# A sparse transformer block on one core: both result rows added by transfers from GpSimd's queue, four consecutive tokens to a partition

## The chip, the cores and the metric

The kernel runs on one core of a Trainium2 chip. The core has five engines with a queue each: TensorE (PE; PEld is its loading of weights), VectorE (DVE), ScalarE (ACT), GpSimd (POOL) and SyncE (SP, which here only issues transfers). Each works through its instructions in order; between engines there are semaphores. The metric is device microseconds (us) of one execution, lower is better.

## What is computed

One block over x of 4 x 1024 tokens of 128 values: attention of 16 heads with a layer norm ahead of and behind it, then a mixture of eight experts, of which each token uses two, and a shared expert that all tokens use:

```python
x = x + layernorm(attention(layernorm(x)))

xn = layernorm(xf) * ln_scale + ln_bias
probs = softmax(xn @ gate_w.T)
tk_probs, tk_idx = top_k(probs, 2)
w = tk_probs / (sum(tk_probs) + EPS), placed at the picked experts
out = swiglu(xf, sWg, sWu, sWd)                       # the shared part
for e in range(8):
    out = out + w[:, e:e+1] * swiglu(xf, Wg[e], Wu[e], Wd[e])

x = x + layernorm(out)
```

Here `xf` is layernorm(x), `swiglu(x, g, u, d)` is `silu(x @ g) * (x @ u) @ d`, and the layer norms have no factors of their own except where written.

## The kernel before

Everything is cut into eight chunks of 512 tokens (`CHUNKS`, `CT`). A chunk lies on the 128 partitions as four rows of 128 values each (`NT` = 4), so `[P, NT, E]`. Before the change, row t of partition p is token 128 t + p of the chunk. The order of the work on each engine is written out by hand, with `wait_ge` on semaphores.

Attention takes most of the time. Beside it, chunk by chunk, TensorE turns the attention's output (`turn_at`), projects it (`project`, which loads slices of `x1T` as weights against `wo`), and VectorE adds it to rows of x that SyncE loads (`load_chunk`). A gate then ranks each token's two experts, and GpSimd scatters each token's row twice to DRAM, sorted by expert, with its weight and its number: `row_ids` writes the number 4096 k + token with an iota, k being the pick (0 or 1).

Then the experts work on tiles of 128 sorted rows. For each tile GpSimd scatters the weighted results (`send_rows`) to `y_d` in DRAM, at the row given by the number that came with them. So `y_d` holds for each pick k the rows of all tokens in order. Meanwhile the shared part goes to `shared[:, c]`; `sh_kept` counts the chunks of it that ScalarE has copied out.

The end works chunk by chunk:

- SyncE waits until all scatters have landed (`y_sent`), then issues `get_y` 16 times: for each chunk and each pick a 256 KB gather from `y_d` to `y_in`. After them it issues the stores of the output (`store`), each behind `yo_ok`.
- VectorE's loop over c: add `y_in` of pick 0 and pick 1 to `shared` (waits on `y_got`), shift of chunk c - 1, statistics of chunk c (`out_stats`: mean and variance, then epsilon added), and the output row of chunk c - 2 (`out_row`).
- GpSimd takes the power -0.5 of each chunk's variances (`out_root`, waits on `ln2`). It is here called the root. The shift of a chunk waits on it (`rstd2_ok`).
- ScalarE normalises the chunk with shift and root to `yn`; VectorE's `out_row` adds `x_mid`, and SyncE stores it.

Of the kernel before, what the change touches and what calls it, by code (L numbers as in the profile page):

```python
# [21 lines left out]
ALU = mybir.AluOpType  # L22
# [3 lines left out]
P = 128  # L26
B, S, E = 4, 1024, 128
# [7 lines left out]
CT = 512  # L35
NT = CT // P
CHUNKS = B * S // CT
# [10 lines left out]
DMA = 16  # L48
TOKENS = B * S
# [6 lines left out]
COL_W, COL_ID = P, P + 1  # L56
# [10 lines left out]
def wait(eng, sem, value):  # L67

    if not isinstance(value, int) or value > 0:
        eng.wait_ge(sem, value)  # L70
# [90 lines left out]
NP = TILES // 2  # L161
# [61 lines left out]
def block_kernel(nc, x_d, wq_d, wqs_d, bq_d, wk_d, wks_d, bk_d, wkv_d, bkv_d, wv_d, bv_d, wo_d, bo_d,  # L223
# [7 lines left out]
    xf_d = nc.dram_tensor("xf_turned", (CHUNKS, P, CT), F32, kind="Internal").ap()  # L231
    y_d = nc.dram_tensor("expert_rows", (PICKS + TILES * P, P), F32, kind="Internal").ap()
    x_v = x_d.rearrange("b (h t p) e -> b h p t e", h=2, p=P)
    out_v = out_d.rearrange("b (h t p) e -> b h p t e", h=2, p=P)

    with ExitStack() as top:
        ps = top.enter_context(nc.psum_tensor("ps", [P, 8, CT], F32))
        psw = ps[:, :, :].rearrange("p b n -> p (b n)")

        def sb(stack, name, shape, dt=F32):  # L240
            return stack.enter_context(nc.sbuf_tensor(name, shape, dt))

        def sem(stack, name):
            return stack.enter_context(nc.semaphore(name))
# [5 lines left out]
        wo = sb(top, "wo", [P, E])  # L250
# [91 lines left out]
        with ExitStack() as one:  # L342
# [16 lines left out]
            turned = sb(one, "turned", [P, 2, CT])  # L359
# [268 lines left out]
        x_rows = sb(top, "x_rows", [P, 2, NT, E])  # L628
        x1T = sb(top, "attn_turned", [P, 2, CT])
# [5 lines left out]
        def xs(q):  # L635

            return xs_last if q == PAIRS - 1 else xs_early
# [26 lines left out]
        at_in = [sem(top, f"at_in{p}") for p in range(2)]  # L664
# [39 lines left out]
        v = nc.vector  # L704

        def load_chunk(sp, c):
            wait(sp, mid_ok, c - 1)
            wait(sp, normed[1], c - 1)
            wait(sp, mid_out[c % 2], DMA * (c // 2))
            sp.dma_start(x_rows[:, c % 2], x_v[c // 2, c % 2]).then_inc(at_in[c % 2], DMA)  # L710

        def store_mid(sp, c):
            sp.wait_ge(mid_ok, c + 1)
# [10 lines left out]
        def scattered(q):  # L724

            return DMA * 2 * PAIR_T * q
# [8 lines left out]
        def row_ids(pool, q):  # L735
            if q < PAIRS - 1:
                wait(pool, sent, scattered(q))
            for c in range(2):
                nc.gpsimd.iota(xs(q)[:, c, :, :, COL_ID], [[TOKENS, 2], [P, NT]], base=CT * (2 * q + c), channel_multiplier=1,
                               allow_small_or_imprecise_dtypes=True).then_inc(ids_ok, 1)  # L740

        def root(pool, k, c):
# [209 lines left out]
        def project(pe, c, bank):  # L952
            if c == 0:
                pe.wait_ge(set_up, 8)
            nc.tensor.matmul(ps[:, bank].rearrange("p (t e) -> p t e", e=E), ones_r[:],
                             bo2[:].unsqueeze(1).to_broadcast([P, NT, E]), start=True, stop=False)
            pe.wait_ge(at_kept, c + 1)
            for t in range(NT):
                last = nc.tensor.matmul(ps[:, bank, t * P:(t + 1) * P], x1T[:, c % 2, t * P:(t + 1) * P], wo[:],
                                        start=False, stop=t == NT - 1)  # L960
            last.then_inc(projected, 1)

# [31 lines left out]
        with ExitStack() as two:  # L994
# [22 lines left out]
            TILE_RING = 9  # L1017
# [4 lines left out]
            shared = sb(two, "shared", [P, CHUNKS, NT, E])  # L1022
# [3 lines left out]
            x_words = expT[:].rearrange("p r h n -> p (r h n)")  # L1026
            xt = x_words[:, 0:TILE_RING * 2 * XW].rearrange("p (r i w) -> p r i w", r=TILE_RING, w=XW)
            yt = x_words[:, TILE_RING * 2 * XW:TILE_RING * 2 * (XW + E)].rearrange("p (r i e) -> p r i e", r=TILE_RING, e=E)
            y_in = x_words[:, 0:2 * CHUNKS * CT].rearrange("p (c k t e) -> p c k t e", c=CHUNKS, k=2, e=E)
            empty = sb(two, "empty", [P, XW])  # L1030
            x_hi = sb(two, "rows_hi", [P, 2, CT], F32R)
            x_lo = sb(two, "rows_lo", [P, 2, CT], F32R)
# [32 lines left out]
            sh_kept = sem(two, "sh_kept")  # L1065
# [18 lines left out]
            y_sent = [sem(two, f"y_sent{r}") for r in range(TILE_RING)]  # L1084

            y_got = [sem(two, f"y_got{k}_{c}") for k in range(2) for c in range(CHUNKS)]
            z_ok = sem(two, "z_ok")
            yo_ok = sem(two, "yo_ok")
            y_out = [sem(two, f"y_out{p}") for p in range(2)]

# [16 lines left out]
            def y_sent_until(r, q):  # L1107

                return DMA * 2 * ((q - r) // TILE_RING + 1)

            def get_y(eng, c, k):
                rows = slice(TOKENS * k + CT * c, TOKENS * k + CT * (c + 1))
                eng.dma_start(y_in[:, c, k], y_d[rows].rearrange("(t p) e -> p t e", p=P)).then_inc(y_got[CHUNKS * k + c], DMA)

            def store(sp, c):
                sp.wait_ge(yo_ok, c + 1)
# [35 lines left out]
            def _(sp):  # L1152
# [21 lines left out]
                def side(g, slot):  # L1174
                    q, r = side_pair(g), g % NG
                    if q < 0:
                        return
                    if (r, slot) == (0, 24):
                        for c in (2 * q, 2 * q + 1):
                            load_chunk(sp, c)  # L1180
                    if (r, slot) == (2, 8):
                        for c in (2 * q, 2 * q + 1):
                            store_mid(sp, c)
                    if (r, slot) == (2, 34):
                        for c in (2 * q, 2 * q + 1):
                            copy_rows(sp, c)
                    if (r, slot) == (3, 4):
                        for c in (2 * q, 2 * q + 1):
                            store_xf(sp, c)

                for g in range(G):
# [3 lines left out]
                    for slot in range(GH * NS):  # L1195
                        side(g, slot)
                        for p, _, at, kind, gg, which, n in items:
                            if at == slot and kind == "neg":
                                sp.wait_ge(wide_used, n + 1)
                                place_neg(gg)  # L1200
                load_chunk(sp, A)
                load_chunk(sp, Z)
                sp.wait_ge(lo_ok, 2)
                for i in range(2):
                    rows = slice(P * i, P * (i + 1))
# [54 lines left out]
                    if q - FIRST_P < CHUNKS:  # L1260
                        get_mid(q - FIRST_P)

                for r in range(TILE_RING):
                    sp.wait_ge(y_sent[r], y_sent_until(r, NP - TILE_RING + r))
                for c in range(CHUNKS):
                    for k in range(2):
                        get_y(sp, c, k)
                for c in range(CHUNKS):
                    store(sp, c)
                for p in range(2):  # L1270
# [3 lines left out]
            def _(pool):  # L1274
# [15 lines left out]
                def rows_sent(q, first, n):  # L1290

                    for i in range(first, first + n):
                        scatter(pool, q, i // PAIR_T, i % PAIR_T)
# [39 lines left out]
                def out_root(c):  # L1333
                    pool.wait_ge(ln2, 4 * c + 3)
                    nc.gpsimd.tensor_tensor(rstd2[:, c], ve2[:, c], neghalf[:], ALU.pow).then_inc(rstd2_ok, 1)
# [17 lines left out]
                for q in range(NP):  # L1353
                    send_rows(q)
                    lo = each_time * (q - first)
                    if 0 <= lo < 2 * PAIR_T:
                        rows_sent(LAST, lo, min(each_time, 2 * PAIR_T - lo))

                for c in range(CHUNKS):
                    out_root(c)  # L1360

# [133 lines left out]
            def _(dve):  # L1495
# [159 lines left out]
                def out_stats(c):  # L1655
                    for t in range(NT):
                        last = v.bn_stats(st2[:, c, t], shared[:, c, t])
                    last.then_inc(ln2, 1)
                    dve.wait_ge(ln2, 4 * c + 1)
                    for t in range(NT):  # L1660
                        last = v.bn_aggr(mv2[:, c, t], st2[:, c, t])
                    last.then_inc(ln2, 1)
                    dve.wait_ge(ln2, 4 * c + 2)
                    v.tensor_scalar_add(ve2[:, c], mv2[:, c, :, 1], EPS).then_inc(ln2, 1)

                def out_shift(c):
                    dve.wait_ge(rstd2_ok, c + 1)
                    v.scalar_tensor_tensor(nb2[:, c], mv2[:, c, :, 0], -1.0, rstd2[:, c], ALU.mult, ALU.mult).then_inc(ln2, 1)
# [141 lines left out]
                def out_row(c):  # L1810
                    dve.wait_ge(normed2, c + 1)
                    dve.wait_ge(mid_back, DMA * CHUNKS)
                    wait(dve, y_out[c % 2], DMA * (c // 2))
                    v.tensor_tensor(yo[:, c % 2], yn[:, c % 2], x_mid[:, c], ALU.add).then_inc(yo_ok, 1)

                for c in range(CHUNKS + 2):
                    if c < CHUNKS:
                        dve.wait_ge(sh_kept, c + 1)
                        for k in range(2):
                            dve.wait_ge(y_got[CHUNKS * k + c], DMA)  # L1820
                            wait(dve, z_ok, (2 * c + 1) * k)
                            v.tensor_tensor(shared[:, c], shared[:, c], y_in[:, c, k], ALU.add).then_inc(z_ok, 1)
                    if 1 <= c <= CHUNKS:
                        out_shift(c - 1)
                    if c < CHUNKS:
                        dve.wait_ge(z_ok, 2 * c + 2)
                        out_stats(c)
                    if c >= 2:
                        out_row(c - 2)
# [302 lines left out]
```

## Time and profile before

| | us |
|---|---|
| median of 3 runs | 811.84 |
| lowest and highest of them | 809.58, 814.57 |
| the profiled execution | 808.48 |
| its span, first to last instruction | 806.7 |

| engine | busy us | share of the span |
|---|---|---|
| PE | 665.7 | 83% |
| DVE | 613.0 | 76% |
| ACT | 501.9 | 62% |
| POOL | 323.3 | 40% |

The shares are means over the whole span, over stages with different limits; a change in one stage has to be read from that stage. The rows in the section below come from one profiled execution. "L1335" is line 1335 of the kernel before. A row of an instruction gives its start, its duration and the idle time of its engine ahead of it with what ended it. SPq and POOLq are the queues that issue transfers; what they show is issuing, not moving data.

### The profile page before, as it was taken

How to read it: one execution, taken by the hardware profiler on the slowest of the kernel's cores; microseconds unless marked ns; L12 is line 12 of the kernel's file. 1: busy time of each engine (PE TensorE's matmuls, PEld its weight loads, DVE VectorE, ACT ScalarE, POOL GpSimd, SP SyncE). 2: the span in 40 equal slices, each digit the busy share in tenths (PEclk: the TensorE clock that was granted, in tenths of full speed). 3: DMA queues.
4: the chain of work that ended last, by engine and by line, in shares of the span. 5: the costliest groups of instructions: out<-in, count | busy, mean ns of one | idle time of the engine just before them, and what ended most of it. 6: DMA issues, size and time to landing. Idle time of an engine off the chain costs nothing.

```text
span 806.7 us, 17218 instructions
## 1 busy us (share of the span) xinstructions
PE 665.7 (83%) x6081; PEld 322.2 (40%) x6112; DVE 613.0 (76%) x1264; ACT 501.9 (62%) x1048; POOL 323.3 (40%) x437
## 2 busy tenths in 40 slices
PE   5777368999989889889889899888888889899930
PEld 2333022333334324234324334323256677678730
DVE  6989758888887897987897987987526575556477
ACT  3655036787767877677768677778666444344434
POOL 3775111122212223173433163533462147776533
PEclk9999579999999999999999999999799999999975
DMA  6446461120131131250221331202614023363183
GB/s 156 134 149 174 120 166 19 50 50 22 32 76 33 20 76 50 54 110 17 56 75 29 74 75 41 65 29 74 190 35 113 27 67 78 96 193 93 44 226 94
DMA packets 88784, 66.18 MB, mean 82 GB/s; under 512 B 27727, under 2 KB 75248, under 8 KB 88702
## 3 DMA queue, kind: packets, MB, share of 16 engines
q1 hardware_dynamic: 80076, 54.24, 26.4%
q0 software_dynamic: 4352, 8.99, 3.4%
q10 hardware_dynamic: 4274, 1.87, 0.9%
q8 instruction: 50, 0.82, 0.4%
q14 instruction: 32, 0.26, 0.1%
HBM read 38.11 MB, written 24.46 MB: 78 GB/s over the span
## 4 chain that ended last, share of the span: by engine, by line
PE 42%; DVE 22%; ACT 7%; issue 7%; POOL 5%; DMA 3%; SPq 2%; POOLq 0%; ACTq 0%; DVEq 0%
DVE block_max L327 12%; PE ps L1916 11%; PE ps L1943 8%; PE ps L312 5%; ACT expT L1408 4%; PE ps L2023 3%; PE ps L319 3%; POOL sorted_rows L756 2%; PE ps L1893 2%; SPq L1161 2%; DMA q_space<-negT 2%; POOL expert_rows L1342 2%; DVE stats L812 1%; PE ps L2004 1%; PE ps L1981 1%
## 5 line engine op out<-in xcount | busy, mean ns | idle before, releaser
L1408 ACT ACTIVATE expT<-ps 128x512 f32<-128x512 f32 (+1 forms) x640 | 325.3, 557 | 134.0 <-PE ps L1943 128.8
L327 DVE TENSOR_REDUCE block_max<-ps 128x8 f32<-128x1024 f32 x288 | 340.1, 1218 | 57.6 <-PE ps L312 38.7
L1916 PE MATMUL ps<-expT,vr 128*9 128x256 f32 (+1 forms) x2560 | 182.0, 366 | 16.7 <-ACT x_in L1368 15.1
L1943 PE MATMUL ps<-q_space,k_space 64*128 64x512 bf16 (+3 forms) x768 | 165.6, 336 | 10.5 <-DMA q_space<-negT 6.7
L312 PE MATMUL ps<-k_space,q_space 64*128 64x128 bf16 (+3 forms) x1152 | 132.9, 281 | 34.3 <-DVE block_max L327 24.4
L1327 POOL TENSOR_SCALAR_AFFINE_SELECT expT<-expT 128x512 f32<-128x512 f32 x128 | 83.0, 660 | 194.8 <-ACT expT L1408 194.7
L1943 PEld LDWEIGHTS ps<-q_space,k_space 64*128 64x128 bf16 x768 | 46.2, 94 | 153.3 <-ACT expT L1408 102.2
L1342 POOL DMA_INDIRECT expert_rows<-expT,tile_to x72 | 69.4, 964 | 56.0 <-ACT expT L1443 38.7
L1916 PEld LDWEIGHTS ps<-expT,vr 128*9 128x9 f32 x2560 | 42.3, 89 | 98.7 <-issue 47.8
L312 PEld LDWEIGHTS ps<-k_space,q_space 64*128 64x128 bf16 x1152 | 49.9, 96 | 73.7 <-DVE block_max L327 58.2
L1280 POOL TENSOR_SCALAR negs<-block_max 128x32 bf16<-128x32 f32 x16 | 4.7, 294 | 133.2 <-DVE block_max L1517 133.2
L756 POOL DMA_INDIRECT sorted_rows<-rows,places x48 | 46.9, 978 | 15.0 <-issue 12.3
L1435 ACT ACTIVATE k_space<-ps 128x512 f32<-128x512 f32 x36 | 21.5, 597 | 46.3 <-PE ps L2006 46.3
L2023 PE MATMUL ps<-w_gu,k_space 128*128 x288 | 41.4, 287 | 4.4 <-DVE k_space L1706 4.4
L1699 DVE TENSOR_TENSOR k_space<-k_space,ps 128x512 f32<-128x512 f32 x36 | 24.7, 687 | 24.8 <-ACT k_space L1435 18.9
L1706 DVE COPY k_space<-ps 128x512 f32<-128x512 f32 x36 | 24.9, 691 | 24.6 <-PE ps L2012 24.5
L2023 PEld LDWEIGHTS ps<-w_gu,k_space 128*128 128x128 f32 x288 | 34.9, 191 | 11.6 <-issue 11.6
L319 PE MATMUL ps<-later,identb 128*128 128x512 bf16 x97 | 33.6, 403 | 5.2 <-issue 5.2
L1443 ACT ACTIVATE expT<-ps,expT 128x128 f32<-128x128 f32 x72 | 22.5, 364 | 23.6 <-PE ps L2023 22.7
L2004 PE MATMUL ps<-w_hi,tile_hi 128*128 x72 | 34.4, 477 | 2.0 <-DVE k_space L1699 1.0
L2006 PE MATMUL ps<-w_hi,tile_lo 128*128 x72 | 28.5, 395 | 0.0
L2005 PE MATMUL ps<-w_lo,tile_hi 128*128 x72 | 28.4, 395 | 0.0
(228 smaller groups left out, 920.6 us busy)
## 6 DMA issues: line engine op xcount, KB each, us to landing
expT<-sorted_rows SPq DMA_DIRECT2D x72, 65.0 KB, 2.0
expT<-expert_rows SPq DMA_DIRECT2D x16, 256.0 KB, 5.5
q_parts<-parts SPq DMA_DIRECT2D x24, 128.0 KB, 2.3
k_parts<-parts SPq DMA_DIRECT2D x24, 128.0 KB, 2.3
q_space<-q_parts SPq DMA_DIRECT2D x32, 96.0 KB
k_space<-k_parts SPq DMA_DIRECT2D x32, 96.0 KB
v_ones<-v_st SPq DMA_DIRECT2D x8, 288.0 KB, 3.1
vr<-v_ones SPq DMA_DIRECT2D x16, 144.0 KB
```

The source lines that it names most:

```text
L312: last = nc.tensor.matmul(ps[:, 2 * odd + e, P * at:P * (at + n)], head_rows(qr, g, 2 * f + e, slice(qi * P, (qi + 1) * P)), head_rows(kr, ...
L319: last = nc.tensor.matmul(ps[:, 2 * odd + e], identb[:], later[:].rearrange("p n k -> p (n k)"), start=False, stop=True, skip_group_check= ...
L327: nc.vector.reduce_max(bm[:, g % 2, 2 * f:2 * f + 2, at:at + 4], ps[:, 2 * odd:2 * odd + 2].rearrange("p h (n k) -> p h n k", k=P), AX_X). ...
L756: nc.gpsimd.indirect_dma_start(out=xs_d, out_offset=bass.IndirectOffsetOnAxis(ap=pos[:, q, k, t:t + 1], axis=0), in_=xs(q)[:, t // NT, k, ...
L1327: nc.gpsimd.affine_select(out=tile, in_=tile, compare_op=ALU.is_ge, fill=0.0, base=0, pattern=[[0, GH], [1, P]], channel_multiplier=-1).th ...
L1342: nc.gpsimd.indirect_dma_start(out=y_d, out_offset=bass.IndirectOffsetOnAxis(ap=to[:, r, i:i + 1], axis=0), in_=yt[:, r, i], in_offset=Non ...
L1408: act.activation(expT[:, (NS * g + s) % PTN, hh, 0:width], ps[:, B_S + n % S_RING, 0:width], ACT.Exp, scale=SCALE).then_inc(exp_ok, 1)
L1916: last = nc.tensor.matmul(ps[32 * hh:32 * hh + VW, B_O, at:at + n], vr[:, g % RING, kt, hh * VW:(hh + 1) * VW], expT[:, (NS * g + s) % PTN ...
L1943: last = nc.tensor.matmul(ps[:, B_S + n % S_RING, col:col + m], head_rows(kr, g, hh, slice(kt * P, (kt + 1) * P)), head_rows(qr, g, hh, sl ...
L2004: nc.tensor.matmul(out, hi, wide_hi[:, bass.ds(at, 2 * INTER)], start=True, stop=False)
L2006: nc.tensor.matmul(out, lo, wide_hi[:, bass.ds(at, 2 * INTER)], start=False, stop=True).then_inc(gu_ok, 1)
L2023: last = nc.tensor.matmul(out, hT[:, q % 2, INTER * i + P * f:INTER * i + P * (f + 1)], wide_down[:, bass.ds(at + P * f, P)], start=f == 0 ...
```

## The change

The two result rows of each token are no longer gathered into `y_in` and added by VectorE. Instead GpSimd issues 16 transfers that read the rows from `y_d` and add them in place onto `shared[:, c]` (`accum_op=ALU.add`): first pick 0 of all eight chunks, each behind its `sh_kept`, then pick 1 of all eight, each behind the landing (`y_got`) of pick 0's. They stand on GpSimd between its last scatter and its first root. VectorE's statistics of a chunk wait for the second landing. SyncE keeps the stores alone.

The tokens of a chunk are laid out anew from the middle of the kernel on: row t of partition p is now token 4 p + t. So a partition's four rows are consecutive in DRAM (2 KB in one piece rather than four of 512 B) in the load of x, in the reading of `y_d` and in the store. The attention's output still comes in the old order, so `project` picks its weights with a step of four, and the numbers of `row_ids` follow.

```diff
+    x_q = x_d.rearrange("b (h p t) e -> b h p t e", h=2, p=P)
-    out_v = out_d.rearrange("b (h t p) e -> b h p t e", h=2, p=P)
+    out_v = out_d.rearrange("b (h p t) e -> b h p t e", h=2, p=P)
...
-            sp.dma_start(x_rows[:, c % 2], x_v[c // 2, c % 2]).then_inc(at_in[c % 2], DMA)
+            sp.dma_start(x_rows[:, c % 2], x_q[c // 2, c % 2]).then_inc(at_in[c % 2], DMA)
...
-                nc.gpsimd.iota(xs(q)[:, c, :, :, COL_ID], [[TOKENS, 2], [P, NT]], base=CT * (2 * q + c), channel_multiplier=1,
+                nc.gpsimd.iota(xs(q)[:, c, :, :, COL_ID], [[TOKENS, 2], [1, NT]], base=CT * (2 * q + c), channel_multiplier=NT,
...
+            turned = x1T[:, c % 2].rearrange("p (n t) -> p t n", t=NT)
             for t in range(NT):
-                last = nc.tensor.matmul(ps[:, bank, t * P:(t + 1) * P], x1T[:, c % 2, t * P:(t + 1) * P], wo[:],
+                last = nc.tensor.matmul(ps[:, bank, t * P:(t + 1) * P], turned[:, t], wo[:],
...
-            def get_y(eng, c, k):
+            def add_y(pool, c, k):
                 rows = slice(TOKENS * k + CT * c, TOKENS * k + CT * (c + 1))
-                eng.dma_start(y_in[:, c, k], y_d[rows].rearrange("(t p) e -> p t e", p=P)).then_inc(y_got[CHUNKS * k + c], DMA)
+                if k == 0:
+                    pool.wait_ge(sh_kept, c + 1)
+                else:
+                    pool.wait_ge(y_got[c], DMA)
+                pool.dma_start(shared[:, c], y_d[rows].rearrange("(p t) e -> p t e", p=P),
+                               accum_op=ALU.add).then_inc(y_got[CHUNKS * k + c], DMA)
...
-                for r in range(TILE_RING):
-                    sp.wait_ge(y_sent[r], y_sent_until(r, NP - TILE_RING + r))
-                for c in range(CHUNKS):
-                    for k in range(2):
-                        get_y(sp, c, k)
                 for c in range(CHUNKS):
                     store(sp, c)
...
+                for r in range(TILE_RING):
+                    pool.wait_ge(y_sent[r], y_sent_until(r, NP - TILE_RING + r))
+                for k in range(2):
+                    for c in range(CHUNKS):
+                        add_y(pool, c, k)
                 for c in range(CHUNKS):
                     out_root(c)
...
-                        for k in range(2):
-                            dve.wait_ge(y_got[CHUNKS * k + c], DMA)
-                            wait(dve, z_ok, (2 * c + 1) * k)
-                            v.tensor_tensor(shared[:, c], shared[:, c], y_in[:, c, k], ALU.add).then_inc(z_ok, 1)
                     if 1 <= c <= CHUNKS:
                         out_shift(c - 1)
                     if c < CHUNKS:
-                        dve.wait_ge(z_ok, 2 * c + 2)
+                        dve.wait_ge(y_got[CHUNKS + c], DMA)
                         out_stats(c)
```

The end of GpSimd's queue, as a difference from before to after (L1342 is `send_rows`, L1335 `out_root`, L1117 of the changed kernel `add_y`):

```order
 L1342 DMA expert_rows<-expT,tile_to 17408x128 x52
+L1117 DMA shared<-expert_rows 128x512 x16
 L1335 TENSOR_TENSOR out_rstd<-out_var_eps,neghalf 128x4 x8
-L994 UNCONDITIONAL_BRANCH
+L996 UNCONDITIONAL_BRANCH
```

Sixteen transfers now stand between the last scatters and the eight roots. On VectorE, one turn of the loop near its end stood like this before (L1814 is `out_row`, L1822 the two adds, L1668 the shift, L1657 to L1664 the statistics):

```order
L1814 TENSOR_TENSOR k_space<-k_space,q_space 128x512
L1822 TENSOR_TENSOR shared<-shared,expT 128x512 x2
L1668 SCALAR_TENSOR_TENSOR out_shift<-out_mean_var,out_rstd 128x4
L1657 BN_STATS out_stats<-shared 128x6 x4
L1661 BN_AGGR out_mean_var<-out_stats 128x2 x4
L1664 TENSOR_SCALAR out_var_eps<-out_mean_var 128x4
```

and stands like this in the changed kernel, whose lines there are five further down:

```order
L1673 SCALAR_TENSOR_TENSOR out_shift<-out_mean_var,out_rstd 128x4
L1662 BN_STATS out_stats<-shared 128x6 x4
L1666 BN_AGGR out_mean_var<-out_stats 128x2 x4
L1669 TENSOR_SCALAR out_var_eps<-out_mean_var 128x4
L1819 TENSOR_TENSOR k_space<-k_space,q_space 128x512
L1673 SCALAR_TENSOR_TENSOR out_shift<-out_mean_var,out_rstd 128x4
```

The pair of adds between the row and the shift is gone; the rest keeps its order.

## Rows read from the trace of the kernel before

**Rows 1.** Stretch, length; PE, PEld, DVE, ACT, POOL busy us (count); clock, DMA, GB/s.

```profile
772.90:782.00 9.10, 2.05 (x16) 1.86 (x16) 8.27 (x36) 3.50 (x9) 2.81 (x2) 0.79 1.11 286
782.00:801.30 19.30, 0.00 (x0) 0.00 (x0) 17.58 (x67) 8.62 (x22) 8.43 (x6) 0.50 0.46 125
801.30:806.70 5.40, 0.00 (x0) 0.00 (x0) 1.50 (x3) 1.65 (x4) 0.01 (x1) 0.50 0.51 146
```

**Rows 2.** Chain that ended last: start us, us, what; up to the first root.

```profile
767.30 2.23 DMA expert_rows<-expT,tile_to
...
769.55 0.03 SPq L1264
...
769.92 0.39 SPq L1113
...
770.36 3.33 DMA expT<-expert_rows
...
773.72 0.70 DVE shared L1822
...
774.45 0.88 DVE out_stats L1657 x4
```

**Rows 3.** The same chain: one interval between two roots.

```profile
776.02 1.43 POOL out_rstd L1335
...
777.48 0.16 DVE out_shift L1668
777.64 0.80 DVE out_stats L1657 x4
...
778.46 0.39 DVE out_mean_var L1661 x4
...
778.87 0.18 DVE out_var_eps L1664
...
779.12 1.40 POOL out_rstd L1335
```

**Rows 4.** Timeline of VectorE: start us, us, engine, line, operation; pairs of adds.

```profile
775.85 1.49 DVE L1822 TENSOR_TENSOR shared<-shared,expT 128x512 f32<-128x512 f32 x2
...
782.62 1.48 DVE L1822 TENSOR_TENSOR shared<-shared,expT 128x512 f32<-128x512 f32 x2
...
786.15 1.48 DVE L1822 TENSOR_TENSOR shared<-shared,expT 128x512 f32<-128x512 f32 x2
```

**Rows 5.** Timeline of GpSimd: the last scatters, the eighth root.

```profile
766.04 0.96 POOL L1342 DMA_INDIRECT expert_rows<-expT,tile_to  x1 [0.55 <-issue]
767.30 0.96 POOL L1342 DMA_INDIRECT expert_rows<-expT,tile_to  x1 [0.30 <-issue]
...
799.89 1.42 POOL L1335 TENSOR_TENSOR out_rstd<-out_var_eps,neghalf 128x4 f32<-128x4 f32 x1 [2.14 <-DVE out_var_eps L1664]
```

**Rows 6.** Single lines: engine, operation, count: ns min/median/max, first, last start us.

```profile
L744 POOL TENSOR_TENSOR rstd<-var_eps,neghalf x16: 996/1034/1388, 261.6 to 617.9; 128x4 f32<-128x4 f32 x16
...
L1335 POOL TENSOR_TENSOR out_rstd<-out_var_eps,neghalf x8: 1387/1414/1417, 776.0 to 799.9; 128x4 f32<-128x4 f32 x8
...
L1211 SPq DMA_DIRECT2D q_space<-x_mid x8: 423/450/1878, 702.7 to 722.7; - x8
...
L1113 SPq DMA_DIRECT2D expT<-expert_rows x16: 387/831/1691, 769.9 to 782.3; - x16
...
L1117 SPq DMA_DIRECT2D out<-k_space x8: 372/373/832, 783.2 to 804.0; - x8
...
L959 PEld LDWEIGHTS ps<-wo,attn_turned x64: 187/192/192, 250.9 to 602.0; 128*128 128x128 f32 x64
...
L1342 POOL DMA_INDIRECT expert_rows<-expT,tile_to x72: 952/958/1332, 631.1 to 767.3; - x72
```

**Rows 7.** Timeline of ScalarE: the last chunk of the shared part copied.

```profile
775.12 0.60 ACT L1422 ACTIVATE shared<-ps 128x512 f32<-128x512 f32 x1 [2.94 <-PE ps L1981]
```

More of the change, by code:

```diff
@@ L1028, in block_kernel @@
             yt = x_words[:, TILE_RING * 2 * XW:TILE_RING * 2 * (XW + E)].rearrange("p (r i e) -> p r i e", r=TILE_RING, e=E)
-            y_in = x_words[:, 0:2 * CHUNKS * CT].rearrange("p (c k t e) -> p c k t e", c=CHUNKS, k=2, e=E)
             empty = sb(two, "empty", [P, XW])
@@ L1086, in block_kernel @@
             y_got = [sem(two, f"y_got{k}_{c}") for k in range(2) for c in range(CHUNKS)]
-            z_ok = sem(two, "z_ok")
             yo_ok = sem(two, "yo_ok")
@@ L1816, in _ @@
                 for c in range(CHUNKS + 2):
-                    if c < CHUNKS:
-                        dve.wait_ge(sh_kept, c + 1)
-                        for k in range(2):
-                            dve.wait_ge(y_got[CHUNKS * k + c], DMA)
-                            wait(dve, z_ok, (2 * c + 1) * k)
-                            v.tensor_tensor(shared[:, c], shared[:, c], y_in[:, c, k], ALU.add).then_inc(z_ok, 1)
                     if 1 <= c <= CHUNKS:
```

## The prediction

> **What bounds the kernel now.** The change edits the last 37 us, so I read the end of the trace. I took the busy time of each engine by stretch first [rows 1]: TensorE has 2.05 us of work left after 772.90 and none after 782.00, while VectorE is busy for 8.27 of 9.10 us and then for 17.58 of 19.30 us. From 772.90 on the end is bound by VectorE and by the short exchange it has with GpSimd: statistics on VectorE, a power on GpSimd (the root), a shift on VectorE.
>
> Then the chain that ended last, in order of time [rows 2]. The last scatter of expert rows is issued by GpSimd at 767.30 and has landed at 769.53. SyncE, which waited for it, issues the first gather at 769.92, the chain takes 3.33 us of transfer, and the add and the statistics of chunk 0 follow. The first root starts at 776.02.
>
> One interval of the same chain [rows 3]: from the root at 776.02 to the next at 779.12 are 3.10 us: 1.43 of root, 0.16 of shift, 0.80 + 0.39 + 0.18 of statistics, and the gaps. So 1.67 us lie outside the root. The two adds of the next chunk, 1.49 us at 775.85, lie under the root here and cost nothing [rows 4]. Later they no longer fit: once the output row of an earlier chunk is added too, the pairs of adds stand 3.53 us apart (782.62 and 786.15). From the first root to the eighth at 799.89 are 23.87 us [rows 5], seven intervals with a mean of 3.41.
>
> From the eighth root to the end of the span are 806.70 - 799.89 = 6.81 us: root, shift, normalisation, last row, store. The profiled execution took 808.48 us, 1.78 more than its span, and 3.36 less than the median of the runs, 811.84. I make the sum against the span and add its change to the median.
>
> **The change, part by part.**
>
> *Adds leave VectorE.* 16 adds of 0.69 us are gone. Their worth is not 11 us but what the intervals lose. Outside the root 1.67 us stay. The root itself took 1.41 us in this stage, always beside an add on VectorE, but 1.03 us in the same form earlier in the kernel [rows 6]. The first two roots now have nothing beside them: 1.67 + 1.03 = 2.70 us each. The other five intervals have the 0.69 us row add under the root, half of what was there, so I put the root half way, at 1.2 us: 2.87 each. Seven intervals are 2 x 2.70 + 5 x 2.87 = 19.75 us against 23.87. Gain: 4.1 us. The eighth root gains another 0.2 us in the tail.
>
> *The gathers move from SyncE's queue to GpSimd's, and become adding transfers.* Nothing stood behind them on SyncE but the stores, which wait for rows anyway. On GpSimd all eight roots stand behind all sixteen of them. The engine works in order, so the first root can't start before the sixteenth transfer has been issued, though its statistics would be ready well before. This is the term that decides.
>
> Sixteen issues times a price. The trace has no direct transfer issued by GpSimd. The nearest row is the indirect one on the same queue, also of 128 rows: 0.96 us busy, and 1.26 us from one start to the next when two follow each other (766.04 and 767.30) [rows 5]. From below, SyncE issued a plain 256 KB load with 2 KB per partition in 0.45 us [rows 6]. From above, since an addition has to read two sources for each write, I take twice the busy time of the indirect one plus its gap, 2 x 0.96 + 0.30 = 2.2 us. I take 1.26, the same queue and the same number of rows.
>
> The waits end where SyncE's did, at 769.9. Then 769.9 + 16 x 1.26 = 790.1 for the first root, 14.0 us later than 776.02 (14.1 with its rounding). In between the eighth transfer waits for the shared part of chunk 7, copied at 775.12 + 0.60 = 775.72 [rows 7]; its turn comes only at 769.9 + 7 x 1.26 = 778.7, so that wait is covered.
>
> *The second transfer of a chunk waits for the landing of the first.* At 1.26 us an issue, eight others lie between; the last one's turn comes at 788.8, about 10 us after its forerunner was issued. A scatter landed in 2.23 us and the first gather's share of the chain was 3.33 us [rows 2], so the cover holds. The price of the addition inside the transfer isn't in the trace. A plain gather of the same bytes, with 512 B rows, took a median of 0.83 us of the queue [rows 6]. Twice that, 1.66 us, for two reads would bring the eighth landing to 771 + 8 x 1.66 + 1.3 = 785.6, still before 788.8. It binds from about 2.06 us on. The Trainium skill (Collectives: The Full Stack, "The bandwidth ceiling") says that a reducing transfer is slower than a copy only through its two source reads, which halve the rate; no run here shows it, and by it this cover would hold.
>
> *Four consecutive tokens to a partition.* It makes 128 rows of 2 KB of what were 512 rows of 512 B. The x loads lie under attention. The store of a chunk already took only 0.37 us to issue [rows 6]; I give it no gain. The output projection now loads its weights with a step of four elements: 64 loads of 0.19 us [rows 6], spread over the attention. I price it at nothing, as they run under the matmuls; if each load took twice as long in the open, it would be 64 x 0.19 = 12.3 us. The token numbers keep their form, and which tokens form a chunk doesn't change, so the expert tiles keep their number.
>
> **Sum.** +14.1 (first root later) - 4.1 (shorter intervals) - 0.2 (last root) = +9.8 us: a span of 816.5, an execution of 818.3, and 811.84 + 9.8 = 821.6 for the median. Written with the price p of an issue, the change is 16p - 10.4: nothing at 0.65 us, +1% (8.1 us, about what a measurement can tell from no change) at 1.16 us.
>
> **The rivals.**
>
> *Issues are cheap; not slower.* If GpSimd issues like SyncE, at 0.45 us, the eighth transfer stands at 775.72 for the last shared chunk, the ninth goes out at 776.2, lands 2.23 to 3.33 us later, and the statistics of chunk 0 end 1.5 us after that: first root at about 780.5, 4.5 us later than before, against 4.3 gained. That is 812.0, no change. For it: 2 KB rows and no list of destinations to read. Against it: none of the 72 scatters on this queue took under 0.95 us [rows 6]. It decides below p = 0.9 (+4 us). The Trainium skill (DMA: Bandwidth & Descriptors, "Issuing engines are not separate DMA queues") calls issue time usually small beside the transfer itself; that would be this rival. The trace of the scatters disagrees: 0.96 us to issue 64 KB, against 0.83 us for a whole gather of 256 KB.
>
> *The adding transfers are slow.* At four times a plain gather, 3.3 us, the queue ends at 771 + 16 x 3.3 = 824 and the last one lands at about 825; statistics (1.5) and the tail (6.6) follow: a span of 833, +26, a median of 838. At 2.5 us the eighth lands at 792.3, the sixteenth is issued by 793.6, and the change is +13. It decides from 2.06 us on.
>
> *The projection's stepped loads show.* Up to +12.3 us on top, 834. Against it: a load is 0.19 us and the engine was never seen to wait for one there.
>
> **How the numbers follow.** Issue-bound at 0.9 to 1.6 us (+4 to +15): 0.60. Cheap issues (-1 to +4): 0.20. Slow additions (+12 to +26): 0.15. Stepped loads: 0.05. Two thirds of the first case lie above +8.1 us, which is 0.40; with 0.15 and 0.04 slower by over 1% has 0.59. Faster by over 1% needs a gain that no term has: the cheapest end is about zero, so 0.03 for what I don't see. Within 1%: 0.38. The range leaves out the lower half of the cheap case and the upper part of the slow one: +3 to +21, 815 to 833.
>
> **What would show it.** Issue spacing on GpSimd after 769.9, near 1.26 us; the first root near 790, with VectorE idle from about 785 until then; roots 2.7 to 2.9 us apart; no change in the projection's weight loads. The prediction is wrong if the spacing is under 1 us, if GpSimd is seen to wait for a landing between the issues, or if the roots keep their 3.4 us.

## The result and the profile after

The changed kernel takes 826.47 us (median of 10 runs, 822.85 to 829.92) against 811.46 us (10 runs) of the kernel before: 15.0 us more, a ratio of 1.0174 with a 95% interval of 1.0146 to 1.0202. 821.6 was predicted, with a range of 815 to 833. The profiled execution took 825.63 us, its span is 823.9.

The span grew by 17.2 us, and its parts are not those of the sum. The profiled execution of the kernel before lay 3.0 us under the median of its runs and this one 0.8 us, so some 2 us of the 17.2 are the spread of single executions. Below, "end" runs from the start of the last scatter to the last instruction.

| part | before | after | change | predicted |
|---|---|---|---|---|
| start of the last scatter | 767.30 | 775.37 | +8.07 | 0 |
| from there to the first root | 8.72 | 20.42 | +11.70 | +14.1 |
| seven intervals between roots | 23.87 | 20.82 | -3.05 | -4.1 |
| from the eighth root to the end | 6.81 | 7.29 | +0.48 | -0.2 |
| end | 39.40 | 48.53 | +9.13 | +9.8 |

GpSimd's timeline of the changed kernel at the end, to be read beside [rows 5] (L1117 an adding transfer, L1335 a root; columns as there; the last scatter starts at 775.37):

```profile
778.30 10.81 POOL L1117 DMA_DIRECT2D shared<-expert_rows  x12 [1.97 <-DMA expert_rows<-expT,tile_to]
789.35 0.87 POOL L1117 DMA_DIRECT2D shared<-expert_rows  x1 [0.23 <-DMA shared<-expert_rows]
790.65 0.86 POOL L1117 DMA_DIRECT2D shared<-expert_rows  x1 [0.43 <-DMA shared<-expert_rows]
...
793.21 0.86 POOL L1117 DMA_DIRECT2D shared<-expert_rows  x1 [0.42 <-DMA shared<-expert_rows]
795.79 1.04 POOL L1335 TENSOR_TENSOR out_rstd<-out_var_eps,neghalf 128x4 f32<-128x4 f32 x1 [1.72 <-DVE out_var_eps L1669]
798.51 1.00 POOL L1335 TENSOR_TENSOR out_rstd<-out_var_eps,neghalf 128x4 f32<-128x4 f32 x1 [1.68 <-DVE out_var_eps L1669]
801.19 1.39 POOL L1335 TENSOR_TENSOR out_rstd<-out_var_eps,neghalf 128x4 f32<-128x4 f32 x1 [1.68 <-DVE out_var_eps L1669]
...
816.61 1.42 POOL L1335 TENSOR_TENSOR out_rstd<-out_var_eps,neghalf 128x4 f32<-128x4 f32 x1 [1.68 <-DVE out_var_eps L1669]
```

Twelve transfers go out in 10.81 us, 0.90 us each on average; their rows overlap, and single ones last up to 2.93 us. The other four wait for the landing of their forerunners, take 0.86 or 0.87 us and stand 1.27 to 1.30 us apart. The sixteenth is out at 794.07. The first two roots take 1.04 and 1.00 us; from the third on, with one row add of VectorE beside them, 1.39 to 1.42, as before with two. The chain that ended last shows what the first root waited for:

```profile
775.37 2.23 DMA expert_rows<-expT,tile_to
...
778.30 6.32 POOL shared L1117 x7
...
784.62 9.57 DMA shared<-expert_rows
...
794.21 0.88 DVE out_stats L1662 x4
```

The ninth transfer, the second addition of chunk 0, is issued at 784.62 and its landing is taken up 9.57 us later, at 794.19. Only then can the statistics begin. So two things end within 0.12 us of each other: the landing of chunk 0, and the issue of the sixteenth transfer behind which the root stands. Of the two the landing binds, as the statistics still follow it: GpSimd stood idle for 1.72 us between the sixteenth issue and the first root. That the two lie so close is no accident of the issue's price: the sixteenth issue is itself released by the landing of the eighth transfer, so both follow the pace of the landings.

The projection's weight loads and matmuls, beside 0.192 us for a load in [rows 6]:

```profile
L961 PEld LDWEIGHTS ps<-wo,attn_turned x64: 307/330/332, 251.5 to 607.9; 128*128 128x128 f32 x64
L961 PE MATMUL ps<-wo,attn_turned x64: 271/397/398, 251.8 to 608.0; 128*128 128x128 f32 x64
```

The chain that ended last goes through the projections of all eight chunks, in the kernel before and in the changed one. Its first such piece in each, the kernel before ahead:

```profile
251.26 0.89 PE ps L959 x8
251.95 1.74 PE ps L961 x8
```

That is 0.85 us more for a chunk and 6.8 us for eight, on the chain and not under it; what the kernel loses by it is measured below (e1, e3).

### The profile page after: what moved, and what is told of

It is laid out like the page before. It is cut to its first block, busy times and chain, and to the rows that moved or that the text cites. A ratio compares the mean times of both kernels' runs of the same rounds, so it can differ in the third digit from the quotient of the medians.

```text
span 823.9 us, 17187 instructions
## 1 busy us (share of the span) xinstructions
PE 675.0 (82%) x6081; PEld 331.8 (40%) x6112; DVE 602.7 (73%) x1248; ACT 502.4 (61%) x1048; POOL 337.1 (41%) x453
## 4 chain that ended last, share of the span: by engine, by line
PE 42%; DVE 20%; ACT 7%; issue 7%; POOL 6%; DMA 4%; SPq 2%; POOLq 0%; ACTq 0%; DVEq 0%
DVE block_max L328 12%; PE ps L1915 11%; PE ps L1942 8%; PE ps L313 5%; ACT expT L1413 3%; PE ps L2022 3%; PE ps L320 2%; POOL sorted_rows L757 2%; SPq L1166 2%; PE ps L1892 2%; PE ps L961 2%; DMA q_space<-negT 2%; POOL expert_rows L1342 1%; PE ps L2003 1%; DVE stats L813 1%
## 5 line engine op out<-in xcount | busy, mean ns | idle before, releaser
L328 DVE TENSOR_REDUCE block_max<-ps 128x8 f32<-128x1024 f32 x288 | 340.1, 1218 | 62.6 <-PE ps L313 43.8
L1342 POOL DMA_INDIRECT expert_rows<-expT,tile_to x72 | 69.2, 961 | 58.2 <-ACT expT L1448 41.8
L757 POOL DMA_INDIRECT sorted_rows<-rows,places x48 | 47.2, 983 | 14.1 <-issue 12.2
```

The lines of the kernel that those rows point to most:

```text
L328: nc.vector.reduce_max(bm[:, g % 2, 2 * f:2 * f + 2, at:at + 4], ps[:, 2 * odd:2 * odd + 2].rearrange("p h (n k) -> p h n k", k=P), AX_X). ...
L757: nc.gpsimd.indirect_dma_start(out=xs_d, out_offset=bass.IndirectOffsetOnAxis(ap=pos[:, q, k, t:t + 1], axis=0), in_=xs(q)[:, t // NT, k, ...
L1342: nc.gpsimd.indirect_dma_start(out=y_d, out_offset=bass.IndirectOffsetOnAxis(ap=to[:, r, i:i + 1], axis=0), in_=yt[:, r, i], in_offset=Non ...
```

## The experiments

The four runs e1 to e4 take the two halves of the change apart, e5 to e7 the new end, e8, e9 and e12 are attempts to gain from what was learned, e10 and e11 close questions. Ratios are to the kernel before, with their 95% intervals.

**e1, only the stepped weights.**

```diff
-                last = nc.tensor.matmul(ps[:, bank, t * P:(t + 1) * P], x1T[:, c % 2, t * P:(t + 1) * P], wo[:],
+            turned = x1T[:, c % 2].rearrange("p (n t) -> p t n", t=NT)
+                last = nc.tensor.matmul(ps[:, bank, t * P:(t + 1) * P], turned[:, t], wo[:],
```

> The kernel before with one edit: the projection picks its 64 weights with a step of four elements; the rows then stand in the wrong order, nothing else is changed. In the changed kernel one such load took 0.330 us against 0.192 and a chunk's eight loads and matmuls 1.90 us against 1.05. Theory, stepped loads cost time in the open: 8 x 0.85 = 6.8 us, so the span grows by 7 to 8 us (+0.9%), all of it ahead of the last scatter, and the end keeps its 39.4 us from last scatter to last instruction. Rival, the eight us ahead of the end come from the loads of x or from the scatters in the new layout: within 1 us of before.

Ratio 1.0059 (1.0033 to 1.0084), 4.7 us by the medians, less than the 6.8 that eight chunks of 0.85 us make, and than the 7 to 8 expected. The end keeps its length: 39.5 us. The weight loads took the same time as in the changed kernel:

```profile
L960 PEld LDWEIGHTS ps<-wo,attn_turned x64: 307/329/340, 250.1 to 606.8; 128*128 128x128 f32 x64
```

So the step costs time by itself.

**e2, the layout without the adding transfers.** The kernel before with `x_q`, `out_v`, the iota, the stepped weights, and the gathers in the new order:

```diff
-                eng.dma_start(y_in[:, c, k], y_d[rows].rearrange("(t p) e -> p t e", p=P))...
+                eng.dma_start(y_in[:, c, k], y_d[rows].rearrange("(p t) e -> p t e", p=P))...
```

> Only the layout: four consecutive tokens to a partition, the projection's stepped weights, and the gathers still plain ones from SyncE, now of 128 rows of 2 KB, with both adds on VectorE. Theory: +7 to +8 us ahead of the last scatter by the stepped loads, and an end of 39.4 us or up to 1 us shorter, as the first gather lands sooner: +6 to +8 us in all. Rival, the adding transfers are to blame for all of the change: within 1 us of before.

Ratio 1.0079 (1.0060 to 1.0098), 5.9 us by the medians; end 39.1 us. The plain gathers of 2 KB rows moved 364 GB/s from 781 to 789 (last column; columns as in [rows 1], where it is 286), yet the first root came 8.68 us after the last scatter, against 8.72. The chain that ended last reaches that root through the last products of the shared part on TensorE and VectorE's adds, not through a transfer.

```profile
781.00:789.00 8.00, 1.77 (x16) 1.58 (x15) 7.27 (x30) 2.86 (x7) 2.81 (x2) 0.74 1.02 364
```

**e3, the changed kernel with contiguous weights.**

```diff
-            act.activation(x1T[:, c % 2], ps[:, bank], ACT.Copy).then_inc(at_kept, 1)
+            act.activation(x1T[:, c % 2].rearrange("p (t n) -> p t n", t=NT),
+                           ps[:, bank].rearrange("p (n t) -> p t n", t=NT), ACT.Copy).then_inc(at_kept, 1)
```

> The changed kernel, but the projection's weights lie contiguous again: ScalarE puts the columns in the new order when it copies the turned attention out. Theory: the 7 to 8 us ahead of the last scatter go away, the end keeps its 48.5 us from last scatter to last instruction, so +9 us against before instead of +15 (820.5). Rival, the step only moves to ScalarE: its eight copies of 0.6 us take longer by more than 0.5 us each and the gain is under 3 us.

Ratio 1.0089 (1.0062 to 1.0117), 820.21 us: 6.3 us less than the changed kernel by the medians, and +8.1 us where that had +15.0, each against its own runs of the kernel before. The end is about the same, 49.2 us for 48.5. The eight copies on ScalarE took a median of 0.595 us (0.598 in e1, where they write in order), so putting the columns in order there is free.

**e4, only the adding transfers, in the old layout** (`"(t p) e -> p t e"` in `add_y`, all layout edits undone).

> Only the adding transfers, in the old layout: each reads and adds 512 rows of 512 B instead of 128 of 2 KB. Nothing ahead of the last scatter should move. Theory A, an issue on GpSimd costs by the number of rows: 0.9 us becomes up to 3.6 us, the first root comes 16 x 3.6 = 58 us after the last landing, +45 us. Theory B, the issue is a fixed price and the transfers bind: a 512 B row moves a little slower than 2 KB, some 1.5 to 1.7 us a transfer instead of 1.28, +12 to +17 us.

Ratio 1.0168 (1.0134 to 1.0201), 12.2 us by the medians, end 51.6 us. The last scatter started at 766.92, so nothing moved ahead of it. Sixteen issues in a row, without idle time:

```profile
769.85 20.95 POOL L1115 DMA_DIRECT2D shared<-expert_rows  x16 [1.97 <-DMA expert_rows<-expT,tile_to]
```

1.31 us each for 512 rows against 0.90 for 128. Theory A is refuted in its size: four times the rows cost not four times the issue but 1.5 times. Theory B had the time, +12 to +17 us, but not the cause: the issue is no fixed price, and the chain that ended last runs through these sixteen issues into the first root, with no landing in between. The layout did what the change needed, in part: it saves 2.4 us of the end (51.6 against 49.2) and costs 6 through the weights.

**e5, transfers that don't add**, otherwise as e3:

```diff
-                               accum_op=ALU.add).then_inc(y_got[CHUNKS * k + c], DMA)
+).then_inc(y_got[CHUNKS * k + c], DMA)
```

> The kernel of the run before with contiguous weights (adding transfers, first root 21.2 us after the last scatter, 49.2 us from there to the end), but its 16 transfers write instead of adding: the addition of the expert rows is left out. Same queue, same waits, same bytes read from DRAM. Theory A, the addition inside the transfer sets the start of the end: a plain one takes about 0.7 to 0.8 us instead of 1.28, landings come in time, the issues stand 0.9 us apart without waits, and the first root starts when the sixteenth is out, 2.9 + 16 x 0.9 = 17.3 us after the last scatter: 4 us less, ratio to before 1.004. Theory B, the queue on GpSimd alone sets it: no change against the adding form, 21 us, 1.009.

Ratio 1.0026 (1.0000 to 1.0052), end 43.6 us, first root 15.5 us after the last scatter in place of 21.2. Theory B falls; A holds and goes further, as the issue itself got cheaper too (duration ns, and landing us, of its 16 transfers):

```profile
L1117 POOL DMA_DIRECT2D shared<-expert_rows x16: 548/548/601, 772.3 to 782.9; - x16
...
  ACT shared L1426: 1.9, 1
...
DMA to landing us min/median/max: 3.0/4.9/5.7
```

A plain issue costs 0.55 us, an adding one 0.87. So this run changes the landings and the price of an issue at once, and doesn't part them. The second row is the wait of the eighth transfer for the last shared chunk, 1.9 us: with cheap issues the cover of that wait is gone, as the cheap-issue rival had it.

**e6, picks in turn**, otherwise as e3:

```diff
-                for k in range(2):
-                    for c in range(CHUNKS):
-                        add_y(pool, c, k)
+                for c in range(4):
+                    add_y(pool, c, 0)
+                for c in range(CHUNKS):
+                    add_y(pool, c, 1)
+                    if c + 4 < CHUNKS:
+                        add_y(pool, c + 4, 0)
```

> Contiguous weights and adding transfers, only their order is changed: after four of pick 0, picks 1 and 0 take turns, so that the second addition of chunk 0 is the fifth transfer instead of the ninth; the roots still stand behind all sixteen. Theory, transfers and queue bind at once: chunk 0 is complete about 8 us after the first issue and its statistics are done by 13 us after the last scatter, but the first root still waits for the sixteenth issue, which waits for landings: it starts 18 to 20 us after the last scatter, 1 to 3 us less than 21.2. Rival, the landing of chunk 0 alone binds: the first root comes 8 us sooner.

Ratio 1.0146 (1.0110 to 1.0182), end 52.6 us: longer than e3's 49.2, and neither theory had that, though the intervals of the two ratios overlap a little. On VectorE chunk 0 is complete early, and its shift then waits 9.7 us:

```profile
786.68 0.87 DVE L1665 BATCH_NORM_STATS2 out_stats<-shared 128x6 f32<-128x128 f32 x4 [8.67 <-DMA shared<-expert_rows]
...
797.88 0.16 DVE L1676 SCALAR_TENSOR_TENSOR out_shift<-out_mean_var,out_rstd 128x4 f32<-128x4 f32 x1 [9.70 <-POOL out_rstd L1335]
```

The root it waits for stands behind the sixteenth issue, and that one was late:

```profile
795.92 0.85 POOL L1117 DMA_DIRECT2D shared<-expert_rows  x1 [1.64 <-DMA shared<-expert_rows]
```

Each second addition is now issued closer behind its forerunner, so GpSimd waits 7.3 us for landings (2.2 in e3). Here the root's place in the queue binds, and the landing of chunk 0 doesn't.

**e7, picks in turn and roots between.** As e6, with `out_root(c - 2)` behind each second addition from c = 2 on, and the last two at the end.

> As with picks in turn, and each root stands two chunks behind its second addition on GpSimd, between the transfers, instead of behind all sixteen. Theory: the first root starts 12 to 14 us after the last scatter, 8 us sooner than 21.2, and as two issues of 0.9 us fit between two roots the interval stays about 3.1 us: 7 to 8 us off, ratio to before 1.000 (0.997 to 1.003). Rival, the waits for landings now hold up the roots behind them: the intervals grow to 4 us and half of the gain is lost.

Ratio 1.0065 (1.0043 to 1.0086), above the 0.997 to 1.003 expected. The first root came 15.4 us after the last scatter (12 to 14 expected), seven intervals took 21.1 us, the end 43.8: 8.7 us less than e6 (6.4 by the medians), from which only the place of the roots differs, and the intervals of these two ratios lie apart. So the queue is a cause beside the transfers, and with its part removed the landing of chunk 0 is what is left: it was taken up at 786.14, the statistics followed, and the root at 787.73 waited for them. Against e3 the end is 5.4 us shorter, but the ratio only 0.24% lower with overlapping intervals; the ends are read from one profile each.

**e8, one add on VectorE.** Contiguous weights, SyncE gathers pick 0 of all chunks and pick 1 of the first two; GpSimd adds pick 1 of chunks 2 to 7:

```diff
+                for c in range(PLAIN, CHUNKS - 1):
+                    add_y(pool, c)
+                out_root(0)
+                add_y(pool, CHUNKS - 1)
+                for c in range(1, CHUNKS):
+                    out_root(c)
```

> An attempt to beat both: contiguous weights in the new layout, SyncE gathers pick 0 of all chunks and pick 1 of the first two as before and VectorE adds those; only pick 1 of chunks 2 to 7 is added by transfers from GpSimd, five ahead of the first root and one behind it. Five issues of 0.9 us end before the first root's time of 8.7 us after the last scatter. Theory: the first root stays at 8.7 to 9.5 us, and with one add and one row under the root the interval is 3.1 us in place of 3.41, 7 x 0.31 = 2.2 us off: ratio 0.997 (0.995 to 1.000). Rival, adding and plain transfers share the engines and chunks come late: intervals above 3.4 us, 1.000 to 1.006.

Ratio 0.9998 (0.9971 to 1.0025): no change. The intervals are 3.1 us from the second root on, but the first is 6.07, as VectorE waits for chunk 1's plain gathers while the adding transfers run beside them:

```profile
779.28 0.69 DVE L1839 TENSOR_TENSOR shared<-shared,expT 128x512 f32<-128x512 f32 x1 [1.94 <-DMA expT<-expert_rows]
...
781.20 0.69 DVE L1839 TENSOR_TENSOR shared<-shared,expT 128x512 f32<-128x512 f32 x1 [1.22 <-DMA expT<-expert_rows]
```

**e9, the adds behind chunk 1.** As e8, but GpSimd waits for chunk 1's second gather first and then issues two additions ahead of each of the first three roots.

> One add on VectorE for chunks 2 to 7 as in the run before (e8), but GpSimd's six adding transfers start only when all four gathers of chunks 0 and 1 have landed, two ahead of each of the first three roots. Theory, in e8 the adding transfers took the engines from chunk 1's gathers (6.07 us from the first root to the second): with these ahead the first interval is back to 3.1 us, all seven are 3.1 to 3.3, the end from last scatter to last instruction is 37 to 38 us instead of 39.4, ratio 0.997 (0.994 to 1.000). Rival, the wait moves to chunk 2, whose adding transfer is now issued later: one interval of 5 us or more and a ratio of 0.999 to 1.002.

Ratio 0.9978 (0.9955 to 1.0001), end 39.2 us. The first interval was 3.4 us. But GpSimd's wait for chunk 1's second gather ended only 9.1 us after the last scatter, and two issues then stood ahead of the first root, which came at 10.4 us. What the intervals gained (22.2 us against 23.87) the root lost.

**e12, one addition ahead of the first root.** As e9, started by pick 0 of chunk 1, one addition ahead of the first root and two behind each root.

> As e9, but GpSimd issues only one adding transfer (chunk 2) ahead of the first root, as soon as pick 0 of chunk 1 has landed, and two behind each root after that. In e9 two issues stood ahead of the first root and it started 10.4 us after the last scatter instead of 8.7. Theory: the first root is back at 8.7 to 9.2 us, the intervals are 3.1 to 3.4 us, the end takes 37.3 to 38.3 us from last scatter to last instruction instead of 39.4; ratio 0.996 (0.993 to 0.999). Rival, chunk 2 or 3 then waits for its adding transfer by as much as the root gained: 39 us and a ratio of 0.998, as in e9.

Ratio 1.0005 (0.9982 to 1.0028), end 39.1 us. The start of the first root is back at 9.0 us, but it lasted 1.86 us, beside an issue still under way (781.24 to 782.22) and two adds. And the rival came in: VectorE then waited 2.25 us for chunk 2's addition.

```profile
787.62 0.69 DVE L1844 TENSOR_TENSOR shared<-shared,expT 128x512 f32<-128x512 f32 x1 [2.25 <-DMA shared<-expert_rows]
```

**e10, the layout with contiguous weights**, that is e2 with e3's copy on ScalarE.

> The layout alone as in e2, with contiguous weights: plain gathers of 2 KB rows from SyncE, both adds on VectorE, no adding transfer. Theory, the layout costs time only through the stepped weights: within 0.2% of before (0.998 to 1.002), where e2 with stepped weights had 1.0079. Rival, something else in the layout costs as well: 1.003 or more.

Ratio 0.9987 (0.9962 to 1.0011), end 39.1 us. Against e2's 1.0079 the stepped weights are all that the layout costs.

**e11, a step of two** (`"p (a n t) -> p a t n"` with t = 2 in place of four).

> The kernel before with the projection's weights picked with a step of two elements (8 bytes) instead of four; the rows then stand in the wrong order. Theory A, the cost of a load grows with the step: between 0.192 and 0.330 us, about 0.24. Theory B, any step costs the same: 0.33 us. Rival C, a step of two is free: 0.19 us.

One execution, of which only the loads are read:

```profile
L960 PEld LDWEIGHTS ps<-wo,attn_turned x64: 193/196/201, 250.5 to 598.2; 128*128 128x128 f32 x64
```

0.196 us: a step of two is all but free, a step of four takes 0.330. That is rival C.

No version beat the kernel before beyond its interval.

## Why the prediction came out as it did

The direction, slower by over 1%, was right and the size half as large again, 15.0 us for 9.8. The step that failed is the one that priced the projection's stepped loads "at nothing, as they run under the matmuls". They don't: 64 loads went from 0.192 to 0.330 us, a chunk's loads and matmuls from 1.05 to 1.90 us; removing the step gave back 6.3 us (e3), and putting it in cost 4.7 alone (e1). It was a rival with 0.05 and a bound of +12.3. Against it stood that TensorE was never seen to wait for a load there. That no wait shows is no sign of slack: the chain that ended last in the kernel before passes through the projection eight times, and the engine on that chain has nothing to hide a longer load in.

By two of the signs that the prediction named it was wrong on the end as well: the issues came at less than 1 us, and GpSimd waited for landings between them. The term of the end, +9.8, measured +9.1, which is luck in part: the first root came 2.4 us sooner than predicted, the intervals gained 1.05 us less and the tail was 0.7 us longer, and these nearly cancel. Step by step:

- *Sixteen issues at 1.26 us, 14.1 us later.* The nearest row was wrong by a third: a direct adding transfer took 0.87 us to issue alone and 0.90 on average in the run of twelve, a plain one 0.55. By issue alone the first root would have come near 793, an estimate from 778.3 and sixteen times 0.90.
- *"Its statistics would be ready well before."* Missed. The ninth transfer landed at 794.19, 15.9 us after the first issue. In the changed kernel the landing sets the first root; the queue alone would have let it start 1.7 us sooner. Plain transfers shortened both (e5, an end 5.6 us shorter than e3), the order of the picks alone left the queue (e6), and roots between the transfers left the landing of chunk 0 (e7).
- *"The cover holds."* Missed. The 0.83 us that was doubled there is a row of SyncE's queue, so the time of an issue and not of a transfer; at the 286 GB/s of [rows 1] 256 KB would take 0.92 us, and twice that 1.83, an estimate. Either was on the safe side for the rate in the steady part, about 1.28 us a transfer, but with issues faster than that the transfers queue up: a landing took 9.7 us in the median, and GpSimd waited four times. From 786.3 to 800.3 the changed kernel moved 204 GB/s (last column). e5's plain transfers from the same queue moved 307 from 778.5 to 784.5, 1.5 times as much, and e2's from SyncE's queue 364, 1.8 times. The Trainium skill (Collectives: The Full Stack, "The bandwidth ceiling") has a reducing step at half the rate of a copy, for its two reads; the direction agrees here, but where only the addition differs the factor is 1.5. The rows, the changed kernel ahead of e5:

```profile
786.30:800.30 14.00, 0.00 (x0) 0.00 (x0) 3.67 (x24) 2.20 (x6) 8.31 (x10) 0.52 1.13 204
778.50:784.50 6.00, 0.00 (x0) 0.00 (x0) 1.13 (x8) 0.00 (x0) 4.48 (x9) 0.66 0.94 307
```

- *Seven intervals at 19.75 us* measured 20.82. The half-way price of a root beside one row add, 1.2 us, was wrong: it took 1.39 to 1.42, as beside two. The price of a root with nothing beside it (1.03) held.
- *The tail, -0.2,* measured +0.48. The eighth root took 1.42 us in both, so its gain of 0.2 didn't come. From its start to the start of the last row on VectorE are 3.39 us in both; from there to the end, with the last store, 3.42 us became 3.90. Why is open.
- *Issues are cheap, not slower:* its first half was near the truth for plain transfers (e5), not for adding ones. The Trainium skill (DMA: Bandwidth & Descriptors, "Issuing engines are not separate DMA queues") calls issue time usually small beside the transfer; the measurement differs here, 0.87 us of issue beside about 1.28 us of transfer.

Open: why the first transfers were slower than the later ones (115 GB/s from 778.3 to 786.3, the start included), and how the 8.07 us ahead of the last scatter in the profile split into the stepped loads (4.7 us in e1 and 6.3 in e3 by the medians, 6.8 on the chain) and the spread of single executions: e3, without a step, had its last scatter at 770.97, 3.7 us later than before, and e4 at 766.92.

## What to carry to other kernels

Work taken off an engine is worth what its interval loses, and a transfer that replaces it has three prices to be asked for one by one: its issue on a queue that others stand behind, its rate, and the landing that the next one waits for. A change of layout is paid where its old order is undone; look for an engine on that path whose copy can permute for free before giving the step to the busiest one. "It runs under something else" needs a row to stand on: idle time of that engine, or a chain that doesn't pass through it.

## What was not expected of the hardware

- A float32 weight load of 128 x 128 took 0.192 us contiguous, 0.196 with a step of 8 bytes and 0.330 with a step of 16 bytes; ScalarE's copy with the same step of 16 bytes, read from PSUM, took 0.595 us against 0.598 in order.
- On GpSimd's queue a direct transfer of 128 rows of 2 KB took 0.55 us to issue, an adding one 0.87 alone and 0.90 in a run, an adding one of 512 rows of 512 B 1.31 in a run, where a scatter of 128 rows took 0.96.
- A root of GpSimd beside one VectorE add of 0.69 us was as slow as beside two.
